# Split expert weights kept in DRAM, and expert blocks of 128 rows, in a mixture-of-experts stage

**Profile.** The page is one execution under the profiler, slowest core; times in us unless marked ns, Lnnn a source line. Parts: engine busy times, 40 slices in busy tenths (PEclk is TensorE's granted clock), DMA queues, the critical chain, the costliest instruction groups (busy, mean ns, idle before and its releaser), DMA issues. The chain is left out here.

```text
span 1679.3 us, 29291 instructions
## 1 busy us (share of the span) xinstructions
PE 1404.3 (84%) x9863; PEld 1091.5 (65%) x9863; DVE 1124.6 (67%) x2316; ACT 782.3 (47%) x1431; POOL 766.3 (46%) x429
## 2 busy tenths in 40 slices
PE   3998898957776876766888888888768999999997
PEld 2887787846665543443666766676756677777775
DVE  7999992756664478976787777778536364444445
ACT  3566665533332155652343434343253366666661
POOL 0000000243331069973535455454242779999980
PEclk9999999979996998887999999999859999999999
DMA  4334330000000222516000000000011355665534
GB/s 203 109 142 150 129 134 0 1 1 1 0 0 18 86 81 89 167 59 118 1 1 1 0 0 0 0 0 1 1 52 60 132 209 193 220 222 199 196 137 163
DMA packets 53477, 137.61 MB, mean 82 GB/s; under 512 B 13569, under 2 KB 38497, under 8 KB 47265
## 3 DMA queue, kind: packets, MB, share of 16 engines
q1 hardware_dynamic: 49664, 126.45, 21.9%
q0 software_dynamic: 3744, 10.29, 1.7%
HBM read 118.15 MB, written 18.58 MB: 81 GB/s over the span
## 5 line engine op out<-in xcount | busy, mean ns | idle before, releaser
L1652 POOL TENSOR_TENSOR b_fold<-b_feat 128x1024 f32<-128x1024 f32 x32 | 75.2, 2349 | 218.1 <-ACT b_feat L1692 218.1
L2156 PE MATMUL g_u<-g_xg,w_b 128*128 128x256 bf16 x1518 | 171.5, 274 | 1.7 <-POOL w_b L1246 1.2
L2168 PE MATMUL g_d<-w_b,g_hb 128*128 128x256 bf16 x1116 | 162.5, 275 | 0.0
L2156 PEld LDWEIGHTS g_u<-g_xg,w_b 128*128 128x128 bf16 x1518 | 147.3, 98 | 22.3 <-POOL w_b L1246 1.3
L447 PE MATMUL ps_mean<-x,diag 128*128 128x256 f32 x512 | 118.3, 390 | 46.1 <-ACT diag L406 46.1
L2332 DVE TENSOR_TENSOR g_hf<-g_silu,g_u 128x256 f32<-128x256 f32 x186 | 75.8, 420 | 119.4 <-ACT g_silu L2273 119.0
L1766 PE MATMUL b_ps_f<-wb,b_xb 128*128 128x512 bf16 x576 | 139.5, 389 | 14.2 <-POOL b_xb L1664 11.9
L447 PEld LDWEIGHTS ps_mean<-x,diag 128*128 128x128 f32 x512 | 98.8, 195 | 64.8 <-ACT diag L406 45.9
L1706 ACT ACTIVATE b_fT<-b_ps_t 128x512 f32<-128x512 f32 x128 | 69.3, 592 | 145.9 <-PE b_ps_t L1777 145.9
L1408 POOL TENSOR_TENSOR h<-h,e_rnd 128x512 f32<-128x512 f32 x64 | 133.2, 2117 | 8.5 <-ACT e_rnd L1464 8.5
L2168 PEld LDWEIGHTS g_d<-w_b,g_hb 128*128 128x128 bf16 x1116 | 94.5, 97 | 64.4 <-issue 39.1
(11 more groups left out here) (262 smaller groups left out, 3254.4 us busy)
## 6 DMA issues: line engine op xcount, KB each, us to landing
w_f<-in_f_up SPq DMA_DIRECT2D x24, 1408.0 KB
x<-in_x SPq DMA_DIRECT2D x16, 2048.0 KB, 7.6
w_f<-in_f_down SPq DMA_DIRECT2D x24, 640.0 KB
e_grow<-gates SPq DMA_DIRECT2D x8, 1024.0 KB, 4.7
g_xr<-slots SPq DMA_DIRECT2D x23, 260.0 KB, 7.5
slots<-zero SPq DMA_DIRECT2D x1, 5888.0 KB, 22.6
w_f<-expert_outputs SPq DMA_DIRECT2D x8, 512.0 KB, 6.9
e_wu_f<-in_f_up SPq DMA_DIRECT2D x8, 352.0 KB, 5.3
```

The lines of the kernel that those rows point to most:

```text
L1652: pool.tensor_tensor(out=fold[:, j, :, :], in0=f[:, :, 0:half], in1=f[:, :, half:F1], op=ALU.add).then_inc(S["folded"], 1)
L2156: last = pe.matmul(ps_u[bank][:, half * SB:(half + 1) * SB], wb[:, slot, wh, w0:w0 + P], x(xh, kc), start=(i == 0), stop=(i == len(parts) ...
L2168: last = pe.matmul(ps_d[n.b][:, a * D:(a + 1) * D], hb[0:w, n.b, hh, c, a * P:(a + 1) * P], wb[0:w, slot, wh, w0:w0 + D], start=(i == 0), ...
```

**Starting point.**

| what | value |
|---|---|
| median of three runs | 1680.97 us (1679.31 to 1681.28) |
| the profiled execution | 1681.01 us, span 1679.3 us |
| TensorE matmul busy over the span | 1404.3 us, 84% |
| 900 to 1000 us (second attention): TensorE, VectorE, ScalarE, GpSimd busy | 88.2, 77.7, 40.6, 53.5 us of 100; 0 GB/s of DMA |
| 1450 to 1500 us (expert blocks): the same | 50.0, 23.2, 32.8, 45.9 us of 50; 213 GB/s, granted clock 1.00 |
| 1200 to 1250 us (gate of the last stage): the same | 33.5, 16.8, 18.1, 13.6 us of 50; granted clock 0.66 |
| GpSimd low halves of 2816 columns | 5.53 us each, 24 times |
| ScalarE high halves of 1408 columns, in the blocks | 1.37 us each |

**Reference program.**

```python
def _swiglu_mlp(x, wgu, wd, inter):
    gu = x @ wgu
    a = jax.nn.silu(gu[:, :inter]) * gu[:, inter:]
    return a @ wd
xt = x.reshape(-1, H)                       # 2048 x 256
base_y = _swiglu_mlp(xt, base_wgu, base_wd, I)   # I = 704
probs = jax.nn.softmax((xt @ gate_w).astype(jnp.float32), axis=-1)
topw, topi = jax.lax.top_k(probs, TOP_K)    # 2 of 8
topw = topw / jnp.sum(topw, axis=-1, keepdims=True)
cw = jnp.zeros((T, E), x.dtype).at[jnp.arange(T)[:, None], topi].add(topw)
out = base_y
for e in range(E):
    out = out + cw[:, e:e + 1] * _swiglu_mlp(xt, exp_wgu[e], exp_wd[e], I)
```

**Change tried.** The weights of the eight experts and of the base network lie in one array of 128 partitions, 4352 columns each. During the second attention, SyncE loads a sixteenth of it at each of the 16 tiles, ScalarE makes the high halves, GpSimd the low ones in two pieces, and SyncE stores both to a DRAM tensor. The last stage loads the two bf16 halves of a block's expert from there, 2.23 MB for each block, into one of four slots (a fifth holds the base network); nothing is split there any more. A block has 128 rows instead of 256, so that there are 39 blocks and 16 base units (12 before the blocks, 4 after). The up products have 128 columns instead of 256, and four of them share a PSUM bank. The last 64 rows of the down weights stand twice, and their two activation halves lie under each other, so that all matmuls of the down product have 128 rows: 17 of them instead of 18 for each 128 rows of tokens.

```diff
-SB = 256
+SB = 128
 NB = (2 * TOK + E1 * (SB - 1)) // SB
 W1 = DC * 2 * HID1
 HF1 = HID1 // P
 HT1 = HID1 - HF1 * P
 RW = D + 4
+WORDS1 = W1 + (HF1 + 1) * D
+CW = (E1 + 1) * WORDS1 // NT
...
-    UP, DOWN = W1, W1 + HF1 * D
-    WORDS = W1 + HF1 * D + D
+    WORDS, SPAN, SLOTS = WORDS1, 2 * WORDS1, 4
...
+        self.b = ctx.enter_context(nc.sbuf_tensor("w1_b", [P, (self.SLOTS + 1) * self.SPAN], BF16))
+        self.base_loaded, self.loaded = K.sem("w1_base_loaded"), [K.sem(f"w1_loaded{s}") for s in range(self.SLOTS)]
+
+    def load(self, eng, e, slot, sem):
+        dst = self.b[:, slot * self.SPAN:(slot + 1) * self.SPAN].rearrange("p (h n) -> p h n", h=2)
+        eng.dma_start(dst, self.split[:, :, ds(e * self.WORDS, self.WORDS)].rearrange("h p n -> p h n")).then_inc(sem, 16)
+
+    def columns(self, i):
+
+        return [((half * HF1 + c) * P) for half in range(2) for c in (2 * i, 2 * i + 1)] if i < 2 else [4 * P, 2 * HF1 * P, (HF1 + 4) * P]
...
+            def fetch(a):
+                wait(sp, low_ready, (a.t - 1) * 2)
+                sp.dma_start(whole[:, a.b, :], ins["f1_words"][:, ds(a.t * CW, CW)]).then_inc(whole_loaded[a.b], 16)
+
+            def store(a):
+                sp.wait_ge(low_ready, a.t * 2 + 2)
+                for hl in range(2):
+                    sp.dma_start(K.split[hl, :, ds(a.t * CW, CW)], halves[:, a.b, hl, :]).then_inc(halves_stored[a.b], 16)
+
+            def step(a):
+                store(a)
+                fetch(a.at(2))
+            fetch(tile(0))
+            fetch(tile(1))
...
             def step(a):
-                for j in range(2):
-                    folds(a, j)
+                folds(a, 0)
+                words_low(a, 0)
+                folds(a, 1)
                 scale(a, 0)
                 if has(a, 1):
                     low(a.at(1))
                 scale(a, 1)
+                pool.wait_ge(S["feat_ready"], a.t * 2 + 2)
+                words_low(a, 1)
+
+            def words_low(a, half):
+
+                cols = slice(half * CW // 2, (half + 1) * CW // 2)
+                pool.wait_ge(high_ready, a.t + 1)
+                pool.tensor_tensor(out=halves[:, a.b, 1, cols], in0=whole[:, a.b, cols], in1=halves[:, a.b, 0, cols],
+                                   op=ALU.subtract).then_inc(low_ready, 1)
...
+                if has(p, 1):
+                    words_high(p.at(1))
+
+            def words_high(a):
+
+                act.wait_ge(whole_loaded[a.b], a.turn * 16 + 16)
+                wait(act, halves_stored[a.b], a.turn * 32)
+                act.activation(halves[:, a.b, 0, :], whole[:, a.b, :], ACT.Copy).then_inc(high_ready, 1)
+            words_high(tile(0))
...
-    HU = 6
+    HU = 12
     N = U + NB
-    assert HU % 2 == 0
+    assert HU % 4 == 0 and SB == P
     NH = HF1 + 1
-    TU = SB // P
+    NU = 3
+    WS = weights.SLOTS
...
+            def fetch_words(n):
+
+                expert = sp.value_load(plan.expert[0:1, ds(n.t - HU, 1)], min_val=0, max_val=E1 - 1)
+                if not isinstance(n.t, int) or n.t >= HU + WS:
+                    sp.wait_ge(S["down_ps"], n.t - WS + 1)
+                weights.load(sp, expert, n.k, weights.loaded[n.k])
+
+            def fetch_rows(n):
                 b = n.t - HU
-                expert = sp.value_load(plan.expert[0:1, ds(b, 1)], min_val=0, max_val=E1 - 1)
-                use = b + 1
-                wait(sp, weights.low_down, use - 1)
-                wait(sp, weights.high_down, use - 1)
-                weights.load(sp, expert, 1 - n.b)
-                if isinstance(n.t, int) and n.t == HU:
-                    sp.wait_ge(S["sent"], 16 * 2 * NT)
                 wait(sp, S["t_ps"], b - 1)
                 wait(sp, S["dest_ready"], b - 1)
-                sp.dma_start(xr[:, n.b, :, :], slots[ds(b * SB, SB), :].rearrange("(p a) m -> p a m", a=TU)).then_inc(xr_loaded[n.b], 16)
-            blocks(sp, fetch)
+                sp.dma_start(xr[:, n.b, :], slots[ds(b * SB, SB), :]).then_inc(xr_loaded[n.b], 16)
+
+            def fetch(n):
+                fetch_rows(n)
+                fetch_words(n.at(1))
+            for n in range(HU, HU + WS - 1):
+                fetch_words(tile(n, WS))
+            sp.wait_ge(S["sent"], 16 * 2 * NT)
+            fetch_rows(tile(HU, WS))
+            fetch_rows(tile(HU + 1, WS))
+            over(sp, HU + 2, HU + NB - 1, fetch, per=WS, peel=HU + WS)
+            fetch_rows(tile(HU + NB - 1, WS))
...
+            def up(n, x, w):
+
+                wait(pe, S["hf_ready"], (n.t - 1) * NU)
+                for i in range(NU):
+                    for j, col in enumerate(weights.columns(i)):
                         parts = [(wh, xh, kc) for wh, xh in ((0, 0), (1, 0), (0, 1)) for kc in range(DC)]
-                        for i, (wh, xh, kc) in enumerate(parts):
-                            w0 = kc * 2 * HID1 + col
-                            last = pe.matmul(ps_u[bank][:, half * SB:(half + 1) * SB], wb[:, slot, wh, w0:w0 + P], x(xh, kc),
-                                             start=(i == 0), stop=(i == len(parts) - 1))
+                        for m, (wh, xh, kc) in enumerate(parts):
+                            c0 = wh * weights.WORDS + kc * 2 * HID1 + col
+                            last = pe.matmul(ps_u[n.b][i][:, j * SB:(j + 1) * SB], w(c0, P), x(xh, kc),
+                                             start=(m == 0), stop=(m == len(parts) - 1))
                     last.then_inc(S["up_ps"], 1)
...
-            def down(n, slot):
+            def down(n, w):
                 pe.wait_ge(S["hb_high"], n.t + 1)
                 pe.wait_ge(S["hb_low"], n.t + 1)
-                wait(pe, S["y_ready"], n.t - 1)
-                for a in range(TU):
-                    parts = [(hh, wh, c) for hh, wh in ((0, 0), (1, 0), (0, 1)) for c in range(NH)]
-                    for i, (hh, wh, c) in enumerate(parts):
-                        w, w0 = (P, W1 + c * D) if c < HF1 else (HT1, DOWN)
-                        last = pe.matmul(ps_d[n.b][:, a * D:(a + 1) * D], hb[0:w, n.b, hh, c, a * P:(a + 1) * P],
-                                         wb[0:w, slot, wh, w0:w0 + D], start=(i == 0), stop=(i == len(parts) - 1))
+                wait(pe, S["y_ready"], n.t)
+                parts = [(hh, wh, c) for hh, wh in ((0, 0), (1, 0), (0, 1)) for c in range(HF1)] + [(0, 0, HF1), (0, 1, HF1)]
+                for m, (hh, wh, c) in enumerate(parts):
+                    c0 = wh * weights.WORDS + W1 + c * D
+                    last = pe.matmul(ps_d[:, 0:D], hb[:, n.b, hh, c, :], w(c0, D),
+                                     start=(m == 0), stop=(m == len(parts) - 1))
                 last.then_inc(S["down_ps"], 1)
...
             def step(n):
 
                 up_block(n)
                 transposes(n.at(1))
-                down_block(n.at(-1), 1 - n.b)
-            over(pe, HU + 1, HU + NB - 1, step, peel=HU + 4)
-            last = tile(HU + NB - 1)
+                down_block(n.at(-1))
+            over(pe, HU + 1, HU + NB - 1, step, per=WS, peel=HU + WS)
...
-            def prepare_up(n, kc):
-                wait(act, S["up_ps"], (n.t - 1) * NH)
-                weights.take_high_up(act, 1 - n.b, n.b, n.half - HU // 2 + 1 + n.b, kc)
...
+            def silus(n):
+                for i in range(NU):
+                    q = n.t * NU + i
+                    act.wait_ge(S["up_ps"], q + 1)
+                    wait(act, S["hf_ready"], q - NU + 1)
+                    act.activation(silu[:, i, :], ps_u[n.b][i][:, 0:2 * SB], ACT.Silu).then_inc(S["silu_ready"], 1)
...
+    down = np.concatenate([down, down[:, whole:]], axis=1)
```

More of the change, by code:

```diff
@@ L86, in __init__ @@
         self.slots_cleared = nc.alloc_semaphore("slots_cleared")
+        self.split = nc.dram_tensor("expert_words", (2, P, (E1 + 1) * WORDS1), BF16).ap()
         self.wg = f("wg1", [P, DC, E1])
@@ L1204 @@
 class ExpertWeights:
-    UP, DOWN = W1, W1 + HF1 * D
-    WORDS = W1 + HF1 * D + D
+    WORDS, SPAN, SLOTS = WORDS1, 2 * WORDS1, 4
     def __init__(self, nc, ctx, K):
[L1213 to L1254, removed]
+        self.split = K.split
@@ L1598, in stage_attention1 @@
         y, yT = sb("y", [P, 2, W]), sb("yT", [P, 2, W])
+        whole = sb("whole", [P, 2, CW])
+        halves = sb("halves", [P, 2, 2, CW], BF16)
         ps = lambda n: ctx.enter_context(nc.psum_tensor("b_ps_" + n, [P, 512], F32))
@@ L1607, in stage_attention1 @@
         S = {n: K.sem("b_" + n) for n in names}
+        whole_loaded = [K.sem(f"b_whole_loaded{b}") for b in range(2)]
+        halves_stored = [K.sem(f"b_halves_stored{b}") for b in range(2)]
+        high_ready, low_ready = K.sem("b_high_ready"), K.sem("b_low_ready")
         block = ctx.enter_context(nc.Block())
@@ L1619, in _ @@
                 sp.dma_start(blank[:, :, D:RW], tail[:, :, :]).then_inc(K.slots_cleared, 16)
+            def fetch(a):
[10 more added lines that the diff above has]
+            fetch(tile(1))
+            over(sp, 0, NT - 2, step)
```

(232 more changed lines are left out.)

11 lines of the change are left out of this document (5 added, 6 removed).

**Effect.** New time over old: 0.9818, so faster.

The kernel takes 1650.36 us (1648.6 to 1651.17, four runs) against 1681.12 us in the same series: a ratio of 0.9818, with a 95% interval of 0.9801 to 0.9835.

A forecast was written before the change was run, and what follows sets the result against it. TensorE bounds the expert blocks before the change, DMA after it. Savings of 50 us (blocks), 10 us (base units) and 5 us (gate), less 5 us for the split, give 1681 - 60 = 1621 us, range 1596 to 1652 us.

The forecast's parts named there:

- 50 us from the blocks: Expert blocks: 39 blocks of 128 rows, limited by DMA, save about 50 us rather than 69 us.
- 15 us from the base units and the gate: Last stage: 16 base units of 5.6 us save 10 us against eight of 12.4; weights not split beside the gate, some 5.
- a cost of 5 us for the split: Second attention: taking in the split of the weights costs some 5 us, with GpSimd's and ScalarE's waits there to use.
- DMA becomes the limit of the blocks: Expert blocks: a block needs 6.8 us of DMA at 367 GB/s, against 5.8 us on TensorE.
- matmuls of 128 columns take half of those of 256: Expert blocks on TensorE: 66 matmuls of 128 columns take 3.7 us, where 66 of 256 columns took 7.31 us.
- three blocks loaded ahead come free: Expert blocks: three are loaded ahead, so only the other 36 count, at 6.8 us each, 245 us.
- The strongest way to the other side: Second attention: GpSimd's and ScalarE's pieces cost 5 us in each of 16 tiles, 80 us, about 1700 us; slower had chance 0.08.

**Why the prediction was right in direction and half the gain was lost.**

**The main cause.** The last stage became 57.5 us faster, and 26 us of that were lost at the start of the second attention, where ScalarE stood 27.9 us for the first weights to be split; with only the first two of these loads issued earlier, the kernel took 1626.65 us. The 16 tiles behind gained 1 us. That makes the 32.5 us between the profiled executions (31 us between the medians). Of the 57.5 us, 43.3 us lie in the blocks and what follows them: 30.6 us from the first to the last block's transposes, 12.7 us behind those. In the blocks the gain is the rows: 39 blocks of 128 rows are 4992, 23 of 256 were 5888. With seven empty blocks added, to have 5888 rows again, the kernel took 1694.2 us, slower than before. A block of 128 rows takes 6.5 to 6.6 us, and 128 rows of a block of 256 took 12.84 / 2 = 6.4 us: for the same rows the blocks are no faster.

**The terms of the forecast.** Forecast were 50 us from the blocks, 15 us from the base units and the gate, and a cost of 5 us for the split. The profiled executions give 37.4 us (30.6 us, and 12.4 - 5.6 us for the last block's up and down products), 20.1 us (14.2 us ahead of the blocks, 5.9 us behind them) and a cost of 25 us. The time lies in the range, but not for the forecast's reasons alone: the largest error is a cost that the forecast looked for at another place, and loads that went quicker than forecast (6.5 us a block instead of 6.8 us, about 11 us over 36 blocks) happened to make up for part of it.

**That DMA becomes the limit of the blocks: right.** Forecast were 6.8 us a block, from 2.49 MB at 367 GB/s, against TensorE's 5.8 us. Measured were 6.5 us, at 387 GB/s with the DMA engines busy 98.5% (1400 to 1550 us). With only the high halves of the weights loaded from the fifth block on, 1.11 MB a block instead of 2.23 MB, the period fell to TensorE's 5.77 us and the kernel took 1621.69 us.

**That matmuls of 128 columns take half of those of 256: right.** In the kernel after, 66 of them take 3.70 us where nothing interrupts them, 56.1 ns each, and 3.68 us, 55.8 ns each, in the run with half the bytes of the weights (granted clock 1.00); 56 ns were taken from the transposes. The Trainium skill, page "TensorE: Matmul & The Clock Gate", section "Wait — 56ns, not 53.3ns?", gives 55.8 ns for this size at the full clock of 2.4 GHz; the trace agrees. The 17 matmuls of the down product take 1.86 us, 109 ns each, where 36 in 5.08 us were 141 ns each, six of them on 64 rows only.

**That three blocks loaded ahead come free: wrong, by some 11 us.** The forecast of the blocks was 36 x 6.8 = 245 us; with the last block's up and down products (3.7 and 1.9 us) the measured stretch is 250.7 + 5.6 = 256 us, though each load was quicker than forecast: 36 x 6.5 us would be 234 us. The forecast let DMA work from the first block on. SyncE's timeline of the kernel after shows that it did not:
```profile
1301.59 2.79 SPq L1221 DMA_DIRECT2D w_b<-expert_words  x3
1340.38 14.79 SPq L2069 DMA_DIRECT2D g_xr<-slots  x3
1355.96 0.40 SPq L1221 DMA_DIRECT2D w_b<-expert_words  x1
...
1368.92 0.41 SPq L1221 DMA_DIRECT2D w_b<-expert_words  x1
```
The fourth block's weights are issued behind the third block's rows, which wait until the first block is transposed and its destinations are read (1351.0 and 1354.6 us); so the fourth slot stays empty for 50 us. The fifth block's weights need the first block's slot, which is free when its down product is done, at 1368.8 us. DMA moved only 27, 120 and 138 GB/s in the three stretches of 10 us from 1340 to 1370 us, while it is the limit of what follows. So the 250.7 us are 17.9 us from the first transposes to the fifth load's issue, 34 loads at 6.5 us (1368.9 to 1590.5 us) and 11.2 us from the last load's issue to the last block's transposes. No run moved these loads: an earlier fourth load alone is worth one load at most, an estimate of 6.5 us, and the rest stays open.

**That the split costs some 5 us in the second attention: wrong, 25 us, and at another place.** The 16 tiles lost nothing: 394.4 us before, 393.3 us after, with GpSimd's pieces of 2.5 us lying in its waits as expected. The strongest way to the other side, that these pieces delay each tile by 5 us, 80 us in all, did not occur. But the argument looked only at waits in the middle of the stage. At its start ScalarE's program has the first piece ahead of the first tile's tokens, and that piece waits for a load issued behind the clearing of the row slots. ScalarE stood 27.9 us there, and TensorE, VectorE and GpSimd behind it. With the two first loads issued ahead of the clearing, and nothing else changed, the kernel took 1626.65 us, and the first of VectorE's sums of that attention, one for each tile, came at 834.4 us instead of 855.1.

**The base units and the gate: right in the main.** Forecast were 15 us, 10 us for the 16 base units and 5 us beside the gate. The gate, the sorting and the 12 units ahead of the blocks gained 14.2 us; behind the blocks, the four other units and the end gained 5.9 us, where the units' lengths alone give 2.4 us (2 x 12.4 - 4 x 5.6). From the last of the second attention's sums to the first base unit's product 35.1 us became 28.9 us (1223.4 to 1258.5 before, 1248.4 to 1277.3 after), and nothing is split beside the gate any more; from there to the first block's transposes 81.7 us became 73.7 us with shorter units. Which part of the first 6 us is due to the split was not tried by itself.

**What to carry to other kernels.**

Work moved into a stage with idle engines cost nothing here in the steady part only; look also at its first use, at what stands ahead of its load in the queue and at what stands behind it in the engine's program. A load whose bytes don't shrink with the block can turn a stage that TensorE bounds into one that DMA bounds when blocks are halved (here 6.5 us a block against TensorE's 5.8 us), so count bytes per block against the rate that the queues show while busy. Smaller blocks may pay by the padding that they save alone: count the rows first.

**What was not expected of the hardware.**

One transfer of 4992 pieces of 16 bytes (78 KB) held SyncE's issue for 10.8 us, in which the engines could have moved 4.2 MB at 387 GB/s (an estimate); with the first two loads of weights moved ahead of it, it held it for 17.0 us, and in the kernel before 5888 such pieces held it for 14.0 us. And the DMA engines sustained 380 to 390 GB/s over the 150 us from 1400 us in all four kernels of 128-row blocks that load both halves of the weights (the change itself, with the first loads moved ahead, with the rows on ScalarE's queue and with 46 blocks), with TensorE at a granted clock of 0.97 to 1.00 beside them; the 367 GB/s while busy that were read from the kernel before, which moved 214 GB/s in the mean, were not their ceiling.
